# State-space layers over delta times x: four states by 32 channels on the partitions, exponents made by the matrix engine on four row strips

## The chip, the cores and the metric

One core of a Trainium2 chip runs the whole program in one launch. The metric is device microseconds of that core; the time before is 10161.0 us, the median of three runs (10157.07 to 10163.91 us). Engines are named as the profile names them: PE (TensorE, with its weight loads PEld), DVE (VectorE), ACT (ScalarE), POOL (GpSimd) and SP (SyncE, which only starts transfers here).

## The reference, cut to what matters

The program is a chain of stages: twelve bidirectional state-space layers, a convolutional attention, a graph attention, a mixture of experts over a graph, a slice attention, a second mixture of experts. The change touches the state-space layers alone. Each runs over a batch of 8, 1024 tokens and 64 channels, with 16 states:

```python
def _ssm(x, dbc_w, dtp_w, dtp_b, A_log, Dp):
    A = -jnp.exp(A_log)
    dbc = jnp.einsum('bld,ed->ble', x, dbc_w)
    delta, Bm, Cm = jnp.split(dbc, [DT_RANK, DT_RANK + D_STATE], axis=-1)
    delta = jax.nn.softplus(jnp.einsum('blr,dr->bld', delta, dtp_w) + dtp_b)
    dA = jnp.exp(delta[..., None] * A)
    dBu = delta[..., None] * Bm[:, :, None, :] * x[..., None]
    # over the tokens: h = dA_t * h + dBu_t;  y_t = sum over n of h[., n] * C_t[n]
    return y + x * Dp

def _block(x, p):          # xp: layer norm of x, then a 64x64 product and a bias
    z = jax.nn.silu(xp)
    x1 = _ssm(softplus(xp @ cfw + cfb), ...)             # tokens forward
    x2 = _ssm(softplus(reversed xp @ cbw + cbb), ...)    # tokens backward, turned back
    return x1 * z + x2 * z + skip
```

## The kernel before

`ssm_stage` (L52) runs 48 turns: 12 layers by 4 pairs of batch elements. In a turn the 128 partitions are 2 batch elements by 64 channels, and the free dimension is the 1024 tokens. A turn of pair p of one layer reads x of that pair as the turn four earlier left it, so that neighbouring turns don't depend on each other, and each turn prepares the next one's inputs while its own recurrences run.

The core of a turn is 32 units (`STEPS`), two directions by 16 states. A unit k is: B of the state copied to all partitions by PE (`copies`, L302) into one of two tiles `B_ps`; its product with delta*x on DVE in place (`input_part`, L616); the decay exp(delta*A) on ACT (`decay`, L455), with A as the scale per partition; the recurrence on DVE over 1024 tokens (`scan`, L630); the product with C on POOL (`output_part`, L535), C being fetched by SP from DRAM to all partitions, one row for 64 of them (`fetch`, L167); and an identity matmul that adds the product into `y_ps` on PE (`add_y`, L308). Four units of the 32 (`ASIDE`) take their input product on POOL instead (L541).

Around the units stand the steps that prepare the other direction and the next turn, given to fixed positions k: layer norm, the projection, two softplus inputs, two deltas, B and C rows. Each is a PE product into the one tile `pp` over both halves of the tokens (L207, L225, L231), read by ACT (L368 to L390, L413 to L431) before the next may overwrite it. A softplus is Abs, Relu, Exp, Ln on ACT (L368, L369, L374, L376) and an addition on POOL. Once a turn ACT loads the table for Silu and the old one again (L401 to L404). The turn ends with the gate on DVE (L636) and the update of x on POOL (L579). Each engine runs its list in the order in which it is written, and waits on counting semaphores.

Of the kernel before, what the change touches and what calls it, by code (L numbers as in the profile page):

```python
# [2 lines left out]
P = 128  # L3
B, C, H, W = 8, 64, 32, 32
L = H * W
# [12 lines left out]
W_C = W_BC + 96  # L18
W_DL = W_C + 32
W_DT = W_DL + P  # L20
V_G, V_LB, V_PB, V_CFB, V_CBB, V_DTB, V_D = range(W_DT + P, W_DT + P + 7)
V_ALOG = V_D + 1
W_COLS = V_ALOG + NST

# [27 lines left out]
def ssm_stage(nc, x_in, params, consts, selectors, c_rows, x_sb):  # L52

# [8 lines left out]
    STEPS = 2 * NST  # L66
    ASIDE = (5, 13, 21, 29)
    DEEP = 4
    PE_SHIFT, SHIFT, LATE = 3, 4, 3

    pe_s = Steps("xc var fold xp cf cb dt0 BC0 rest0 low0 dt1 BC1 rest1 D0 low1 D1")
    act_s = Steps("xc sq lnv rstd fold A_exp D A_neg xn xp cf_abs cf_relu cf_exp cf_ln cb_abs cb_relu cb_exp cb_ln "
                  "dt_abs0 dt_relu0 dt_exp0 dt_ln0 C_copy0 B_hi0 B_mid0 B_parts0 "
                  "dt_abs1 dt_relu1 dt_exp1 dt_ln1 C_copy1 B_hi1 z B_mid1 B_parts1")
    def inside(step):

        turn, k = step
        return turn * (STEPS - len(ASIDE)) + k - sum(m < k for m in ASIDE)

    def aside(turn, k):  # L80

        return turn * len(ASIDE) + sum(m < k for m in ASIDE)

    pool_s = Steps("xhat u0 u1 delta0 dx0 delta1 dx1")

    with ExitStack() as ctx:
# [6 lines left out]
        def some(name, shape, count=2):  # L93
            return [sb(f"{name}_{i}", shape) for i in range(count)]

        par = sb("par", [P, W_COLS])
        con = sb("con", [P, K_COLS])
        sel = sb("sel", [96, NST, P], bf16)
        minus = [sb(f"minus{i}", [96, 96], bf16) for i in range(2)]
        negA, next_negA = sb("negA", [P, NST]), sb("next_negA", [P, NST])  # L100
        w_dt, w_d = sb("w_dt", [P, P]), sb("w_d", [P, P])
        xc, sq, xp, z, gz = (sb(n, [P, L]) for n in ("xc", "sq", "xp", "z", "gz"))
        xn, rstd = xc, sq
        relu, soft = some("relu", [P, L]), some("soft", [P, L])
        start = sb("start", [P, 12])

        u, delta, dx = some("u", [P, L]), some("delta", [P, L]), some("dx", [P, L])
        Bpart = [sb(f"Bpart_{d}", [96, L], bf16) for d in range(2)]
        digit = sb("digit", [96, L], bf16)
        BCrow = some("BCrow", [4 * NST, L])  # L110
        drive = sb("drive", [P, L])
        dA, hst, hC, Cb = (some(n, [P, L], DEEP) for n in ("dA", "h", "hC", "Cb"))

        pp = ctx.enter_context(nc.psum_tensor("pp", [P, L], fp32))
        y_ps = ctx.enter_context(nc.psum_tensor("y_ps", [P, L], fp32))
        B_ps = [ctx.enter_context(nc.psum_tensor(f"B_ps{i}", [P, L], fp32)) for i in range(2)]

        loaded, par_loaded, a_ready, carried = (sem(n) for n in ("loaded", "par_loaded", "a_ready", "carried"))
        pe_done, act_done, pool_done = sem("pe_done"), sem("act_done"), sem("pool_done")
        b_ready, decay_ready, dbu_ready, scanned, prod_ready, y_added = (  # L120
            sem(n) for n in ("b_ready", "decay_ready", "dbu_ready", "scanned", "prod_ready", "y_added"))
        c_stored = [sem(f"c_stored{i}") for i in range(2)]
        c_here = [sem(f"c_here{i}") for i in range(DEEP)]
        gated, updated, sel_set = sem("gated"), sem("updated"), sem("sel_set")
        aside_here, aside_decay, aside_dbu = sem("aside_here"), sem("aside_decay"), sem("aside_dbu")

        halves = [slice(0, HALF), slice(HALF, L)]

        def vec(col):
            return par[:, col:col + 1]  # L130

# [6 lines left out]
        def dir_of(k):  # L138

            return (k % STEPS) // NST, k % NST  # L140

        def at(it, j):

            return (it, j) if j < STEPS else (it + 1, j - STEPS)

        with nc.Block() as block:
            @block.sync
            def _(sp):
                sp.dma_start(x_sb[:, :, :], x_in).then_inc(loaded, 16)
                sp.dma_start(con[:, :], consts).then_inc(loaded, 16)  # L150
                for half in range(2):
                    sp.dma_start(soft[half][0:96, :], selectors[:, half * L:(half + 1) * L]).then_inc(loaded, 16)
                sp.dma_start(par[:, :], params[0, :, :]).then_inc(par_loaded, 16)

                def store_rows(d, t):

                    sp.wait_ge(act_done, act_s.after(f"C_copy{d}", t))
                    sp.dma_start(c_rows[d, :, :], BCrow[d][:, :]).then_inc(c_stored[d], 16)

                def fetch(k, t):  # L160

                    d, n = dir_of(k)
                    if n == 0:
                        sp.wait_ge(c_stored[d], t * 16 + 16)
                    for i in range(2):
                        row = c_rows[d, (2 + i) * NST + n:(2 + i) * NST + n + 1, :].broadcast_to([C, L])
                        sp.dma_start(Cb[k % DEEP][i * C:(i + 1) * C, :], row).then_inc(c_here[k % DEEP], 16)  # L167

                def fetch_aside(k):

                    d, n = dir_of(k)
                    for i in range(2):
                        row = c_rows[d, i * NST + n:i * NST + n + 1, :].broadcast_to([C, L])
                        sp.dma_start(drive[i * C:(i + 1) * C, :], row).then_inc(aside_here, 16)

                def turn(t, last_turn):

                    for k in range(STEPS):
                        if k == 9:
                            store_rows(1, t)  # L180
                            if not last_turn:
                                sp.wait_ge(pe_done, pe_s.after("D1", t) - 1)
                                sp.dma_start(par[:, :], params[bass.ds((t + 1) // PAIRS, 1), :, :].rearrange("o p w -> (o p) w")
                                             ).then_inc(par_loaded, 16)
                        if k == 27 and not last_turn:
                            store_rows(0, t + 1)
                        if (k + 6) % STEPS in ASIDE and not (last_turn and k + 6 >= STEPS):
                            sp.wait_ge(scanned, t * STEPS + k - 1)
                            fetch_aside((k + 6) % STEPS)
                        if k + DEEP >= STEPS and last_turn:  # L190
                            continue
                        sp.wait_ge(prod_ready, t * STEPS + k + 1)
                        fetch((k + DEEP) % STEPS, t + (k + DEEP) // STEPS)

                store_rows(0, 0)
                for k in range(DEEP):
                    fetch(k, 0)
                fetch_aside(ASIDE[0])
                with sp.Fori(0, TURNS - 1) as it:
                    turn(it, False)  # L200
                turn(TURNS - 1, True)

            @block.tensor
            def _(pe):
                def product(lhsT, rhs, out=pp):
                    for hs in halves:
                        last = nc.tensor.matmul(out[0:lhsT.shape[1], hs], lhsT, rhs[:, hs], start=True, stop=True)  # L207
                    last.then_inc(pe_done, 1)

                def after_act(name, turn):  # L210
                    pe.wait_ge(act_done, act_s.after(name, turn))

                def after_pool(name, turn):
                    pe.wait_ge(pool_done, pool_s.after(name, turn))

                def skip_term(d):

                    for hs in halves:
                        last = nc.tensor.matmul(y_ps[:, hs], w_d[:, :], u[d][:, hs], start=False, stop=False)
                    last.then_inc(pe_done, 1)  # L220

                def rows(t, d):

                    for hs in halves:
                        last = nc.tensor.matmul(pp[:, hs], par[:, W_BC:W_BC + P], u[d][:, hs], start=True, stop=True)  # L225
                    last.then_inc(pe_done, 1)

                def take_off(i):

                    for hs in halves:  # L230
                        last = nc.tensor.matmul(pp[0:96, hs], minus[i][:, :], digit[:, hs], start=False, stop=True, skip_group_check=True)  # L231
                    last.then_inc(pe_done, 1)

                def prepare_backward(t, k):

                    if k == 1:
                        after_act("B_parts0", t)
                        after_pool("u1", t)
                        product(w_dt[:, :], u[1])
                    elif k == 3:  # L240
                        after_act("dt_relu1", t)
                        rows(t, 1)
# [3179 lines left out]
```

## Time and profile before

| | us |
|---|---|
| median of the runs | 10161.0 |
| span of the profiled execution | 10143.9 |
| PE busy | 8072.4 |
| DVE busy | 7637.6 |
| POOL busy | 6836.4 |
| ACT busy | 5145.0 |

The span is read against the median: the profiled execution is 17 us below the median, which is what lies around the first and the last instruction, with the scatter of the runs. The page's tenths of busy time show the state-space stage in slices 3 to 24 of 40: there DVE and POOL stand at 9 tenths, PE at 8, ACT at 6. The rest of the program has other engines in front and is not changed.

### The profile page before, as it was taken

Reading aid. Unit: us, or ns where it says so; the run is one execution under the profiler, and the core shown is the slowest. Engines: PE = TensorE matmul, PEld = TensorE weight load, DVE = VectorE, ACT = ScalarE, POOL = GpSimd, SP = SyncE. Lnnn points to the kernel's source line nnn. Section 1 sums busy time; section 2 is a strip of 40 time slices with the busy share of each in tenths; the row PEclk is TensorE's granted clock in tenths of the full one; section 3 lists DMA queues with packets and bytes.
Section 4 is the critical chain, followed back from the end, with each engine's and each line's share of the span. In section 5 each row is a group of like instructions: output and inputs, shape, how many; then the busy total and the mean of one; then the engine's idle time right before and its main releaser. Section 6 shows DMA issues by size and latency. Waiting matters only on the chain. (4 is left out here: it accounts for less than half of the span.)

```text
span 10143.9 us, 112154 instructions
## 1 busy us (share of the span) xinstructions
PE 8072.4 (80%) x34375; PEld 3940.3 (39%) x34375; DVE 7637.6 (75%) x6811; ACT 5145.0 (51%) x6135; POOL 6836.4 (67%) x3865
## 2 busy tenths in 40 slices
PE   0158888888888888888888879799969999984769
PEld 0123333333333333333333333233347777763522
DVE  8769999999999999999999963377735555544144
ACT  0046666666666666666666633277725544431123
POOL 0059999999999999999999973400047777763047
PEclk9679999999999999999999989699969999985579
DMA  0056666666666666666666650000022222210022
GB/s 10 0 135 180 179 177 176 181 175 180 180 175 177 177 183 176 179 180 177 178 177 183 176 115 1 11 1 1 1 32 27 29 27 27 27 23 6 0 72 89
DMA packets 386408, 1065.36 MB, mean 105 GB/s; under 512 B 106626, under 2 KB 130050, under 8 KB 383890
## 3 DMA queue, kind: packets, MB, share of 16 engines
q1 hardware_dynamic: 338994, 1044.56, 39.1%
q0 software_dynamic: 47136, 17.04, 3.7%
q8 instruction: 181, 2.97, 0.1%
q14 instruction: 97, 0.79, 0.0%
HBM read 996.37 MB, written 63.50 MB: 104 GB/s over the span
## 5 line engine op out<-in xcount | busy, mean ns | idle before, releaser
L535 POOL TENSOR_TENSOR hC<-h,Cb 128x1024 f32<-128x1024 f32 x1536 | 3603.7, 2360 | 431.6 <-DVE h L630 399.4
L630 DVE TENSOR_TENSOR_SCAN h<-dA,B_ps 128x1024 f32<-128x1024 f32 x1344 | 3073.4, 2287 | 156.3
L308 PE MATMUL y_ps<-hC,con 128*128 128x512 f32 x6144 | 2969.4, 606 | 80.7 <-DVE gz L636 80.3
L455 ACT ACTIVATE dA<-delta,negA 128x1024 f32<-128x1024 f32 x1344 | 1537.3, 1146 | 1199.8 <-DVE h L630 1199.1
L616 DVE TENSOR_TENSOR B_ps<-dx,B_ps 128x1024 f32<-128x1024 f32 x1344 | 1623.5, 1208 | 167.1 <-PE B_ps L302 167.1
L308 PEld LDWEIGHTS y_ps<-hC,con 128*128 128x128 f32 x6144 | 1185.5, 194 | 1143.9 <-issue 940.8
L2696 POOL DMA_INDIRECT g_got<-scratch_node,g_idx x1152 | 1147.6, 996 | 359.9 <-issue 350.8
L302 PE MATMUL B_ps<-Bpart,sel 96*128 96x512 bf16 x2688 | 827.1, 390 | 648.0 <-DVE h L630 645.9
L2746 PE MATMUL g_pick<-g_third,g_hot 128*128 128x256 bf16 x10752 | 1262.2, 274 | 0.0
L2746 PEld LDWEIGHTS g_pick<-g_third,g_hot 128*128 128x128 bf16 x10752 | 1020.7, 98 | 204.5 <-issue 81.4
L2792 ACT ACTIVATE g_hot<-g_fill 128x512 bf16<-128x512 f32 x896 | 486.0, 594 | 650.1 <-PE g_fill L2729 649.2
L302 PEld LDWEIGHTS B_ps<-Bpart,sel 96*128 96x128 bf16 x2688 | 209.7, 99 | 1526.3 <-DVE h L630 1233.9
L2857 DVE COPY_PREDICATED g_pick<-g_bits,g_pick 128x512 f32<-128x512 int32 (+3 forms) x896 | 368.8, 412 | 536.8 <-PE g_pick L2746 508.6
L2541 POOL DMA_INDIRECT scratch_place<-r_adst,start_idx x64 | 63.1, 985 | 905.7 <-DVE r_adst L2576 886.4
L1387 ACT ACTIVATE g_both<-g_ab 128x1024 f32<-128x1024 f32 x512 | 497.2, 1023 | 207.8 <-PE g_ab L1309 207.3
L1309 PE MATMUL g_ab<-g_query,g_key 32*128 32x512 f32 x2048 | 492.5, 627 | 9.5 <-ACT g_both L1387 9.1
L1445 DVE TENSOR_REDUCE g_mrow<-g_top 128x1 f32<-128x1024 f32 x256 | 313.6, 1225 | 232.4 <-PE g_top L1337 223.3
L541 POOL TENSOR_TENSOR drive<-dx,drive 128x1024 f32<-128x1024 f32 x192 | 453.5, 2362 | 1.0 <-DMA drive<-scratch_c_rows 1.0
L630 DVE TENSOR_TENSOR_SCAN h<-B_ps,drive 128x1024 f32<-128x1024 f32 x192 | 434.9, 2265 | 0.0
L368 ACT ACTIVATE soft<-pp,par 128x1024 f32<-128x1024 f32 x192 | 213.1, 1110 | 412.3 <-PE pp L207 412.3
L2172 PE MATMUL o_ps<-o_con,o_key 128*128 128x128 f32 x224 | 50.3, 417 | 451.4 <-DVE o_key L2225 370.0
L592 POOL MEMSET start<- 128x1 f32 x1 | 0.1, 99 | 574.2 <-DMA soft<-in_selectors 574.2
(500 smaller groups left out, 11608.9 us busy)
## 6 DMA issues: line engine op xcount, KB each, us to landing
Cb<-scratch_c_rows SPq DMA_DIRECT2D x3072, 256.0 KB, 4.0
drive<-scratch_c_rows SPq DMA_DIRECT2D x384, 256.0 KB, 5.2
eb_share<-scratch_gate_rows SPq DMA_DIRECT2D x128, 256.0 KB, 3.5
scratch_c_rows<-BCrow SPq DMA_DIRECT2D x96, 256.0 KB, 4.0
scratch_edge<-g_out SPq DMA_DIRECT2D x64, 384.0 KB, 2.3
par<-in_ssm SPq DMA_DIRECT2D x48, 395.5 KB, 5.0
g_got<-scratch_node,g_idx POOLq DMA_INDIRECT x1152
scratch_place<-s_zero SPq DMA_DIRECT2D x4, 1024.0 KB, 10.4
```

The source lines that it names most:

```text
L302: last = nc.tensor.matmul(B_ps[k % 2][:, hs], sel[:, n, :], Bpart[d][:, hs], start=True, stop=True)
L308: last = nc.tensor.matmul(y_ps[:, hs], con[:, K_ID:K_ID + P], hC[k % DEEP][:, hs], start=(k == 0), stop=(k == STEPS - 1))
L455: A(dA[k % DEEP][:, :], delta[d][:, :], ACT.Exp, scale=negA[:, n:n + 1]).then_inc(decay_ready, 1)
L535: G.tensor_tensor(hC[k % DEEP][:, :], hst[k % DEEP][:, :], Cb[k % DEEP][:, :], ALU.mult).then_inc(prod_ready, 1)
L541: G.tensor_tensor(drive[:, :], dx[dir_of(k)[0]][:, :], drive[:, :], ALU.mult).then_inc(aside_dbu, 1)
L616: V.tensor_tensor(B_ps[k % 2][:, :], dx[dir_of(k)[0]][:, :], B_ps[k % 2][:, :], ALU.mult).then_inc(dbu_ready, 1)
L630: V.tensor_tensor_scan(hst[k % DEEP][:, ::step], decayed[:, ::step], driven[:, ::step], 0.0, ALU.mult, ALU.add).then_inc(scanned, 1)
L1309: last = M(pair_ps[h][:, halves[branch]], key[p % 3][rows, j * P:(j + 1) * P], query[p % 3][rows, halves[half]], start=True, stop=True)
L1387: A(both[g % 2][:, h, :, :].rearrange("p a t -> p (a t)"), pair_ps[h][:, :], ACT.Exp).then_inc(exped, 1)
L2696: nc.gpsimd.indirect_dma_start(out=got[g][:, j, :], out_offset=None, in_=node_tbl, in_offset=Off(ap=idx[b % 2][:, at + j:at + j + 1], axis ...
L2746: last = nc.tensor.matmul(to, ones[:, q, v, k, :], third[part][:, v * RESTS:(v + 1) * RESTS, :].rearrange("p r f -> p (r f)"), start=(v == ...
L2792: A(hot[unit_no(c, u) % 2][:, q, half * 2:half * 2 + 2, :, :].rearrange("p v k e -> p (v k e)"), full("match", (c, u), half, q)[:, :], ACT ...
```

## The change

The recurrence is rewritten for g = h / (delta*x), so that the input is B alone and the decay is exp(delta*A + ln of delta*x one token back - ln of delta*x). That has these parts:

- The partitions of a unit are 4 states by 32 channels. A unit is one direction, one half of the tokens, four states (`jq`) and one batch element b; its free dimension is 2 halves of the channels by 512 tokens. There are again 32 units of 128x1024 in a turn. The second half of the tokens starts from the last column of the first.
- The exponent is made on PE: for a couple of units (both b) eight matmuls of 32 rows into the two 128x1024 tiles `ring`, each strip of 32 rows first with the rates, then with the difference of the logarithms `q` (`exponents`). ACT takes Exp from PSUM (`decay`). The two tiles of `ring` are all there are: the next couple's exponents wait until both have been read (`e_read`).
- B of a unit is one matmul of 512 columns, read by both scans of 512. The product L616 on DVE and the four on POOL (L541) are gone. POOL and ACT get new steps: two logarithms, two differences and a table of rates 128x512.
- C is fetched once for two units (4 transfers of 32 partitions a couple). Six products with C of 32 move from POOL to DVE (new `ASIDE`).
- The sum over states is four matmuls of 32 columns into `y_ps`, for two units at once, closed every 8 units; DVE multiplies the sum by delta*x (`scale_y`, 4 a turn), and PE adds forward, backward and skip terms (`combine`, jobs comb0, comb1).
- `pp` and `y_ps` are one bank, so each preparing step is now two jobs of 512 tokens with a position each (`front`, `back`), and each job waits until the one before it has been read (`begin`). z, gz and others lie in `t_sb`.

The order at a position k on PE and on ACT, and what each waits for:

```diff
+    front = {1: "rest1_0", 3: "rest1_1", 22: "rest0_0", 24: "rest0_1"}
+    back = {0: "BC1_0", 1: "low1_0", 2: "BC1_1", 3: "low1_1", 4: "xc_0", 5: "xc_1", 6: "comb0",
+            7: "var_0", 8: "var_1", 9: "fold", 10: "sk_0", 11: "sk_1", 12: "xp_0", 13: "xp_1",
+            14: "cf_0", 15: "cf_1", 16: "cb_0", 17: "cb_1", 19: "dt0_0", 20: "dt0_1",
+            21: "BC0_0", 22: "low0_0", 23: "BC0_1", 24: "low0_1", 25: "dt1_0", 26: "dt1_1", 30: "comb1"}
...
+                def begin(body, name, last):
+
+                    ge(pe, job_read, serial(body, name, last) - 1)
...
+                def exponents(t, c, opened=False):
...
+                    ge(pe, e_read, t * UNITS + 2 * c)
...
+                    for s in range(4):
+                        M(ring[s // 2][:, halves[s % 2]], rates[strip(s), jq * P:(jq + 1) * P], delta[d][strip(s), halves[half]],
+                          start=True, stop=False)
+                    for s in range(4):
+                        made = M(ring[s // 2][:, halves[s % 2]], stack[strip(s), :], q[d][strip(s), halves[half]],
+                                 start=False, stop=True)
+                        if s % 2 == 1:
+                            made.then_inc(e_made, 1)
...
+                    ge(pe, scanned, t * SCANS + 2 * (k - 2) + 2)
+                    M(B_ps[k % 2][:, :], sel[:, 2 * jq + b, :], Bpart[d][:, halves[half]], start=True, stop=True).then_inc(b_made, 1)
...
+                    for s in range(4):
+                        added = M(y_ps[strip(s), :], stack[:, 0:STRIP], hC[(2 * c + s // 2) % OUTS][:, halves[s % 2]],
+                                  start=c % 4 == 0, stop=c % 4 == 3)
...
+                    for k in range(UNITS):
+                        c = k // 2
+                        job(t, front.get(k), first, last)
+                        if not (last and k + 1 >= UNITS):
+                            inputs(t, k + 1, last)
+                        if k % 2 == 0:
+                            if c >= LATE:
+                                add_y(t, c - LATE)
+                            elif not first:
+                                add_y(t - 1, c - LATE + COUPLES)
+                        elif not (last and c + 2 >= COUPLES):
+                            exponents(t, c + 2)
+                        job(t, back.get(k), first, last)
...
+                    act.wait_ge(e_made, t * UNITS + k + 1)
+                    ge(act, scanned, t * SCANS + 2 * (k - DECAYS) + 2)
+                    A(dA[k % DECAYS][:, :], ring[k % 2][:, :], ACT.Exp, scale=-1.0).then_inc(e_read, 1)
...
+                    for k in range(UNITS):
+                        job(t, front.get(k), last)
+                        if not (last and k + 2 >= UNITS):
+                            decay(t, k + 2)
+                        job(t, back.get(k), last)
```

After `job(t, back.get(k), last)` ACT's list has, at some positions, work for the next turn that needs no PE product (`between`: the Exp and Ln of a softplus at 15, 17, 20 and 26, the Exp of the layer norm at 8, its scaling at 11, a logarithm at 25, the rates at 29) and `early` (a logarithm at 7, Silu with its two table loads at 9). On DVE:

```diff
+                    for dh in range(2):
+                        out = hst[k % STATES][:, halves[dh]]
+                        begin = 0.0 if k // GROUP % 2 == 0 else out[:, end:end + 1]
+                        V.tensor_tensor_scan(out[:, ::step], dA[k % DECAYS][:, halves[dh]][:, ::step],
+                                             B_ps[k % 2][:, ::step], begin, ALU.mult, ALU.add).then_inc(scanned, 1)
```

## Rows read from the trace of the kernel before

**Rows 1.** The page, part 1: span, and busy time of each engine.
```profile
span 10143.9 us, 112154 instructions
PE 8072.4 (80%) x34375; PEld 3940.3 (39%) x34375; DVE 7637.6 (75%) x6811; ACT 5145.0 (51%) x6135; POOL 6836.4 (67%) x3865
```

**Rows 2.** Windows: PE, PEld, DVE, ACT, POOL busy, then granted clock, DMA share, GB/s.
```profile
1200.00:1800.00 600.00, 508.62 (x1301) 212.17 (x1300) 568.55 (x331) 379.63 (x380) 553.13 (x244) 0.98 0.69 179
```

**Rows 3.** Groups by line and form, whole span: count, busy us, mean ns, idle before.
```profile
L535 POOL TENSOR_TENSOR hC<-h,Cb 128x1024 f32<-128x1024 f32 x1536 | 3603.7, 2360 | 431.6 <-DVE h L630 399.4
L630 DVE TENSOR_TENSOR_SCAN h<-dA,B_ps 128x1024 f32<-128x1024 f32 x1344 | 3073.4, 2287 | 156.3
...
L616 DVE TENSOR_TENSOR B_ps<-dx,B_ps 128x1024 f32<-128x1024 f32 x1344 | 1623.5, 1208 | 167.1 <-PE B_ps L302 167.1
...
L455 ACT ACTIVATE dA<-delta,negA 128x1024 f32<-128x1024 f32 x1344 | 1537.3, 1146 | 1199.8 <-DVE h L630 1199.1
```

**Rows 4.** The gate's line: durations min/median/max, first and last start in us.
```profile
L636 DVE TENSOR_TENSOR gz<-z,y_ps x48: 1211/1211/1222, 745.7 to 5959.4; 128x1024 f32<-128x1024 f32 x48
```

**Rows 5.** Groups of DVE and ACT that size the new operations, whole span.
```profile
L2905 DVE TENSOR_TENSOR_SCAN g_O<-g_R,g_X 128x660 f32<-128x660 f32 x64 | 98.0, 1531 | 2.2
...
L1387 ACT ACTIVATE g_both<-g_ab 128x1024 f32<-128x1024 f32 x512 | 497.2, 1023 | 207.8 <-PE g_ab L1309 207.3 <-DVE g_E L1438 0.5
...
L376 ACT ACTIVATE soft<-soft,con 128x1024 f32<-128x1024 f32 x192 | 220.9, 1150 | 6.3
...
L401 ACT ACT_TABLE_LOAD x48 | 61.6, 1283 | 0.9
...
L1410 ACT ACTIVATE g_key<-g_side,g_con 128x512 f32<-128x512 f32 x32 | 22.0, 688 | 48.2 <-PE g_side L1355 48.2
...
L1411 ACT ACTIVATE g_plain<-g_side 128x512 f32<-128x512 f32 x32 | 18.9, 590 | 0.0
```

**Rows 6.** PE in order of time, graph attention: start, us, tile rows*columns, count.
```profile
6901.39 0.70 PE L1337 MATMUL g_top<-g_plain,g_key 32*128 32x512 f32 x2
6901.40 0.70 PE L1309 MATMUL g_ab<-g_query,g_key 32*128 32x512 f32 x2
6901.92 0.59 PE L1337 MATMUL g_top<-g_plain,g_key 32*128 32x512 f32 x2
6901.94 1.44 PE L1309 MATMUL g_ab<-g_query,g_key 32*128 32x512 f32 x6
6903.31 1.06 PE L1323 MATMUL g_sum<-g_E,g_val 128*32 128x512 f32 x8
6904.30 0.70 PE L1337 MATMUL g_top<-g_plain,g_key 32*128 32x512 f32 x2
```

**Rows 7.** PE and ACT in order of time, one turn: whole products and a hand-over.
```profile
2471.74 1.02 PE L207 MATMUL pp<-xp,par 128*128 128x512 f32 x2
...
2494.57 0.60 PE L231 MATMUL pp<-digit,minus 96*96 96x512 bf16 x2
...
2495.20 1.02 ACT L386 ACTIVATE digit<-pp 96x1024 bf16<-96x1024 f32 x1 [1.45 <-PE pp L231]
```

**Rows 8.** The same stretch of PE: a short pause, a longer one, and what follows each.
```profile
2475.79 0.60 PE L302 MATMUL B_ps<-Bpart,sel 96*128 96x512 bf16 x2 [1.31 <-DVE h L630]
2476.23 1.88 PE L308 MATMUL y_ps<-hC,con 128*128 128x512 f32 x4
2480.73 3.53 PE L207 MATMUL pp<-u,w_dt 128*128 128x512 f32 x4 [2.62 <-POOL u L527]
```

**Rows 9.** Windows, columns as in Rows 2: the first preparation, and the product after the pause.
```profile
580.00:620.00 40.00, 22.19 (x29) 7.07 (x30) 0.00 (x0) 21.73 (x24) 11.71 (x5) 0.59 0.03 7
...
2480.00:2487.00 7.00, 6.27 (x13) 2.58 (x14) 3.44 (x3) 3.33 (x4) 7.00 (x4) 0.76 0.55 155
```

**Rows 10.** PE in order of time in the first preparation.
```profile
590.78 3.78 PE L207 MATMUL pp<-xc,par 128*128 128x512 f32 x4 [4.06 <-ACT xc L428]
```

More of the change, by code:

```diff
@@ L65, in ssm_stage, with serial, after, inside @@
     TURNS = LAYERS * PAIRS
[L66 to L84, printed above, removed]
+    UNITS = 2 * NST
+    COUPLES = UNITS // 2
+    SCANS = 2 * UNITS
+    GROUP = 8
+    GROUPS = UNITS // GROUP
+    DECAYS, STATES, OUTS, ROWS = 4, 8, 4, 4
+    LATE = 3
+    ASIDE = (3, 6, 15, 17, 20, 24)
+    front = {1: "rest1_0", 3: "rest1_1", 22: "rest0_0", 24: "rest0_1"}
+    back = {0: "BC1_0", 1: "low1_0", 2: "BC1_1", 3: "low1_1", 4: "xc_0", 5: "xc_1", 6: "comb0",
[3 rows of a table added]
+    everything = [jobs[k] for k in range(UNITS) for jobs in (front, back) if k in jobs]
+    own_jobs = [n for n in everything if n[:2] in ("sk", "co") or n[:-2] in ("BC1", "rest1", "low1")]
+    opening = [n for n in everything if n not in own_jobs]
+    FULL = len(everything)
+    def serial(body, name, last=False):
+        if isinstance(body, int) and body < 0:
+            return opening.index(name) + 1
+        i = (own_jobs if last else everything).index(name)
+        missing = isinstance(body, int) and body == 0 and i < everything.index("comb0")
+        return body * FULL + len(opening) + i + (1 if missing else 0)
+    class Ahead(Steps):
+        def after(self, name, turn):
+            return turn * len(self.names) + self.names.index(name) + 1
+    act_a = Ahead("rstd xn w_d cf_exp cf_ln cb_exp cb_ln dt0_exp dt0_ln lr0 dt1_exp dt1_ln rates")
+    act_e = Ahead("lr1 z")
+    pool_a = Ahead("xhat u0 u1 delta0 dx0 q0 delta1")
+    pool_e = Ahead("dx1 q1")
+    def inside(t, k):
+        return t * (UNITS - len(ASIDE)) + k + 1 - sum(m < k for m in ASIDE)
+    def aside(t, k):
+        return t * len(ASIDE) + 1 + sum(m < k for m in ASIDE)
     with ExitStack() as ctx:
@@ L101, in ssm_stage @@
+        rates = sb("rates", [P, QUADS * P])
         w_dt, w_d = sb("w_dt", [P, P]), sb("w_d", [P, P])
-        xc, sq, xp, z, gz = (sb(n, [P, L]) for n in ("xc", "sq", "xp", "z", "gz"))
+        xc, sq, xp = (sb(n, [P, L]) for n in ("xc", "sq", "xp"))
         xn, rstd = xc, sq
[L104 to L108, printed above, removed]
@@ new lines, in ssm_stage @@
+        u, delta, dx, q = some("u", [P, L]), some("delta", [P, L]), some("dx", [P, L]), some("q", [P, L])
+        lr = sb("lr", [P, L + 2])
+        rows = some("rows", [P, L])
+        Bpart = [sb(f"Bpart_{d}", [PARTS, L], bf16) for d in range(2)]
+        digit = sb("digit", [PARTS, HALF], bf16)
+        dA, hst, hC, Cb = (some(n, [P, L], count) for n, count in (("dA", DECAYS), ("h", STATES), ("hC", OUTS), ("Cb", ROWS)))
+        pp = ctx.enter_context(nc.psum_tensor("pp", [P, HALF], fp32))
@@ L176, in turn @@
[L176 to L193, printed above, removed]
@@ L204, in _ @@
             def _(pe):
[L205 to L214, printed above, removed]
@@ L345, in _, with job @@
-                for k in range(STEPS - LATE, STEPS):
-                    pe.wait_ge(prod_ready, (TURNS - 1) * STEPS + k + 1)
-                    add_y(k)
+                    elif name[:3] == "dt1":
+                        pe.wait_ge(pool_ahead, pool_a.after("u1", t))
+                        product(w_dt[:, :], u[1][:, in_half(name)])
+                def job(t, name, first, last):
+                    if name is None:
+                        return
+                    if name in opening:
+                        if not last:
+                            ahead(t + 1, name)
+                    elif not (first and name == "comb0"):
+                        own(t, name, last)
@@ new lines, in _ @@
+                pe.wait_ge(loaded, 64)
+                pe.wait_ge(sel_set, 3)
+                for name in opening:
+                    ahead(0, name)
+                for c in range(2):
+                    exponents(0, c)
+                inputs(0, 0, False)
+                turn(0, True, False)
+                with pe.Fori(1, TURNS - 1) as it:
+                    turn(it, False, False)
+                turn(TURNS - 1, False, True)
+                for c in range(COUPLES - LATE, COUPLES):
+                    add_y(TURNS - 1, c)
@@ new lines, in job, with turn @@
+                def job(t, name, last):
+                    if name is None or name[:4] == "comb":
+                        return
+                    if name in opening:
+                        if not last:
+                            ahead(t + 1, name)
+                    else:
+                        own(t, name, last)
+                def turn(t, first, last):
+                    for k in range(UNITS):
[3 more added lines that the diff above has]
+                        job(t, back.get(k), last)
+                        early(t, k, first, last)
+                        if not last:
+                            between(t + 1, k)
@@ L508, in _ @@
+                for k in range(UNITS):
+                    for jobs in (front, back):
+                        if jobs.get(k) in opening:
+                            ahead(0, jobs[k])
+                    between(0, k)
+                for k in range(2):
+                    decay(0, k)
+                turn(0, True, False)
+                with act.Fori(1, TURNS - 1) as it:
+                    turn(it, False, False)
+                turn(TURNS - 1, False, True)
             @block.gpsimd
@@ new lines, in turn @@
+                def turn(t, first, last):
+                    for k in range(UNITS):
+                        if k not in ASIDE:
+                            output_part(t, k)
+                        early(t, k, first, last)
+                        if not last:
+                            ahead(t + 1, k)
+                G.memset(lr[:, :], 0.0).then_inc(pads_set, 1)
+                for k in range(UNITS):
+                    ahead(0, k)
+                turn(0, True, False)
+                with pool.Fori(1, TURNS - 1) as it:
+                    turn(it, False, False)
@@ new lines, in gate, with turn @@
+                def gate(half):
+                    V.tensor_tensor(gz[:, halves[half]], z[:, halves[half]], pp[:, :], ALU.mult).then_inc(job_read, 1)
+                def turn(t, first, last):
+                    for k in range(UNITS):
+                        scan(t, k)
+                        if k - 3 in ASIDE:
+                            output_aside(t, k - 3)
+                        if k == 4 and not first:
+                            scale_y(t - 1, 3)
+                        elif k == 7 and not first:
+                            dve.wait_ge(job_made, serial(t, "comb0", last))
+                            gate(0)
+                        elif k in (12, 20, 28):
+                            scale_y(t, (k - 12) // GROUP)
+                        elif k == 31:
+                            dve.wait_ge(job_made, serial(t, "comb1", last))
+                            dve.wait_ge(act_early, act_e.after("z", t))
+                            if not first:
+                                dve.wait_ge(updated, t)
+                            gate(1)
```

781 lines of the change are left out of this document (371 added, 410 removed).

## The prediction, made before the result was known

> **What bounds the kernel now.** I read the page first, for the span and the busy time of each engine [rows 1], then the windows of busy time inside the state-space stage [rows 2], then the groups by line [rows 3], and last the stretches in order of time. The stage is one pattern repeated 48 times. The gate's line gives its period: (5959.4 - 745.7) / 47 = 110.9 us a turn [rows 4]. In a window of 600 us DVE is busy 568.6 us, or 95% [rows 2]. The groups say with what: 28 units of a scan (2.29 us) and a product (1.21), four with the scan alone, and a gate, 28 x 3.50 + 4 x 2.29 + 1.2 = 108.4 us of the 110.9 [rows 3]. POOL is next, ACT waits for the scans (1199 us before L455 [rows 3]). So DVE's work sets the period, and whatever else happens in the turn is hidden behind it.
>
> **DVE and POOL after the change.** The product L616 goes, 28 x 1.21 = 33.9 us a turn. The scans become 64 of 512 columns. No row has that length; the scans of 660 and 1024 columns [rows 5, 3] lie 2.08 ns a column apart, which gives 1531 - 148 x 2.08 = 1223 ns, 78.3 us a turn (the bounds are half of a long one, 1.14, and the 660 row, 1.53). Six products of 1024 (1.21 each, 7.3 us) and six of 512 (under 0.7 each, 4.2) come on. DVE's sum is 89.8 us. POOL keeps 26 of 32 output products, loses the four input products and has ten others (normalisation, two u, two delta, two dx, two q, update): 36 x 2.36 = 85.0 us [rows 3]. By these two the turn would fall to some 92 us. The question is what takes DVE's place.
>
> **PE's new pieces.** A float32 matmul of 512 columns on the full array shows as two records; two of them take 1.88 us and one alone 1.02 [rows 8, 7], so 0.94 in a row. A bf16 one of 96 rows is 0.30 in a row [rows 7], 0.35 to 0.4 alone. For strips of 32 rows the graph attention has the pattern: from 6901.39 to 6903.31 PE runs six such matmuls, the first four on four strips at once, the last two on two strips, and the time is 1.92 us, that of two full matmuls one behind the other [rows 6]. So strips do run together, and a couple's eight exponent matmuls, two on each strip, cost about 1.92 us until the next kind may start, 2.0 until the result is there. The first two of those four rounds, with all four strips at work, start 0.53 us apart instead of 0.43: if that held for all rounds it would be 2.2. Four matmuls of 32 columns took 0.99 us, switch to the row strips included (6903.31 to 6904.30), against 3.76 for the sum over a couple before. PE's own sum is 16 x 1.92 + 16 x 1.0 + 32 x 0.3 + 28 full products x 0.94 + 8 x 0.35 = 85 us, not a bound in itself.
>
> The Trainium skill (TensorE: Matmul & The Clock Gate, section Measured speedup vs the span model) gives 3.07 times, not 4, for four row tiles of 512 columns. By that, an estimate, the eight would take 8 x 0.94 / 3.07 = 2.45 us and the turn would be 16 x 0.5 = 8 us longer; these rows show no such loss over the two rounds with four strips, only 0.1 us, so I stay with 1.92.
>
> **ACT's list.** Its instructions in a turn: 32 decays from PSUM at 1.02 (the row of the same form) = 32.7; 20 halves with a bias at 0.69 = 13.8; 22 plain halves at 0.59 = 13.0; 13 of 1024 columns from SBUF between 1.02 and 1.15, say 1.1, = 14.3; two table loads 2.6; three small ones 1.2 [rows 5]. The sum is 77.6 us, under DVE's. But ACT has to wait for PE in a way that it did not before, and this is where I see the end of the turn.
>
> **The loop between ACT and PE.** `ring` holds one couple. At an odd position k, PE may start the exponents of the couple after next only when ACT has read unit k+2 (`e_read`), which ACT does at the same position k. Behind the exponents PE has its back job of k, and ACT, in order too, waits for that job before its next decay, though that decay's exponents are there. So in each couple these stand one behind the other: decay, even job, decay, hand-over, exponents, odd job's product, odd job's reading, and whatever ACT has behind it. A hand-over is 0.03 to 0.05 us (2494.57 + 0.60 to 2495.20 [rows 7]). Example, from the reading of xp_1 to that of cf_1: xp_1 0.69, wait for cf_0 until 2.30 after the start (B 0.3, sum over states 1.0, product 1.0), its reading 1.27, decay 1.0, hand-over, exponents and cf_1's product 3.0, together 7.6 us. DVE's share of a couple is 89.8 / 16 = 5.6. The scans can't help: the decay of a unit and its B lie behind this loop, and buffers of four decays don't shorten a loop that closes every couple.
>
> What ACT waits in a turn, added up: 16 couples x 2.07 for the exponents with their hand-overs = 33.1. The odd job's product behind them: 8 full ones x 0.95 = 7.6 (positions 5, 13 to 25), low1 2 x 0.35 = 0.7, fold 0.5, sk_1 with two products 1.9, var_0, which stands behind comb0 and the gate on DVE, 2.3, comb1 before position 31, 2.2; together 15.2. At even positions and in front jobs, where PE's answer isn't hidden by a decay: BC1_0 1.2, BC1_1 0.7, xc_0 0.7, cf_0 0.6, dt0_1 0.1, four rest products 0.4 each; together 4.9. Sum 53.2 us. A turn is 77.6 + 53.2 = 130.8 us at full clock, against 110.9. DVE, at 89.8 of 130.8, would stand idle for a third of the turn. POOL's delays have room: a product of C is wanted by PE four positions, some 15 us, after it may start.
>
> **PE's clock.** PE will have more pauses than now. In the rows a pause of 2.62 us is followed by a product of 3.53 us instead of 1.88 [rows 8], with the granted clock at 0.76 in the 7 us around it [rows 9], which is part 1.2 and part 2.4 GHz; a pause of 1.31 us just before is followed by records of full speed (0.60, then 1.88). In my timeline of a turn PE pauses for 3 us or more at six places, where ACT has long work of its own: positions 8 and 9 (Exp, Silu and tables), 15, 17, 20 and 26 (Exp and Ln). What follows each is exponents, on the path. Six times 3.53 - 1.88 = 1.65 us is 9.9 us. Nothing, if the clock holds, and more, if shorter pauses of 2 us count too, are the bounds. I take the six: 140.7 us.
>
> **The sum.** 47 turns x (140.7 - 110.9) = +1401 us. The last turn prepares nothing and runs about 25 us shorter than now, since ACT then has few jobs and DVE less to do. The opening preparation runs at half rate now (3.78 us a product [rows 10], clock 0.59 [rows 9]), and gets the second delta, a logarithm, a difference and the first exponents (7.6 of products and readings at that rate, 2.2 of Exp and Ln, 2.4 of POOL; 1.2 and 2.4; 4: some 20 us) and twice as many hand-overs: some +30. Fetching C once for two units halves the traffic (DMA 0.69 busy [rows 2]), and costs or gives nothing, since POOL waits for the scans, not for C [rows 3]. Net +1405 us: the span goes from 10143.9 to about 11550, the runs, 17 us above it, from 10161 to 11570.
>
> **The rivals.**
> 1. The same loop at full clock: PE is used 85 of 131 us, and pauses may fall so that the clock holds. 130.8 us a turn, 10161 + 47 x 19.9 + 5 = 11,100. For it: the clock is 0.98 now [rows 2]. Against: the pause of 2.62 us.
> 2. The clock stays down through most of the turn, since every couple has a pause of 1.5 us or more. Then exponents take 3.85, jobs 1.9: 16 x 1.95 + 13 x 0.95 + 5 = +48 on 130.8, 179 us a turn, about 13,350. For it: the first preparation, products with pauses of 2 to 4 us between, ran at half rate throughout [rows 9, 10]. Cases between this and mine fill 12,000 to 13,300.
> The Trainium skill (TensorE: Matmul & The Clock Gate, section HAM oscillation) describes this rival as a kernel whose every tile starts at the low clock because a wait precedes each. The trace bears it out for the opening, not for the running turn.
> 3. Faster: PE's answers don't stand in ACT's way. The place is the hand-over at odd positions; if the waits of a turn stay under 110.9 - 77.6 = 33.3 us, instead of 53.2, the change gains, and with all of them hidden DVE binds: 89.8 plus the 2.5 us that it idles now, 92.3 us a turn, 47 x 18.6 = 874 us, so 9,300; with half hidden, no gain. For it: all four engines sum to under 90 us. Against: no order of the lists lets ACT pass its own wait.
> 4. The strips don't run together here (same rates tile, other banks than in the rows): eight in a row are 7.5 us, 16 x 5.6 = +90 us a turn, over 15,000. Only this would mean that the change doesn't do what it says.
>
> **How the numbers follow.** Chances: forecast 0.45 (turn 134 to 150 us, 11,250 to 12,000); rival 1 0.25 (turn 123 to 134, from 10,730, its low end with 0.1 us less for every ACT instruction that follows another directly); rival 2 and what lies between 0.14; rival 3 0.13; rival 4 0.03. The range 10,730 to 12,400 takes the first two and part of the third, some 0.77. A measurement of this kernel can tell 0.2% from no change. Slower by over 0.2%: 0.45 + 0.25 + 0.14 + 0.03 = 0.87; faster 0.12 and within 0.2% 0.01, out of rival 3.
>
> **What would show it.** In the new profile: L-lines of the gates should be some 140 us apart from turn to turn; DVE busy near 65% in the stage, with its idle time ended by ACT's decays or by B; ACT idle before its jobs, ended by PE, in all some 50 us a turn; a group of exponent matmuls whose busy time is near 1.9 us a couple; granted clock about 0.9 in the stage. The forecast is wrong if DVE stays above 90% busy, if ACT's idle time is under 33 us a turn, or if the odd jobs come less than 3 us after the decay before them.

## The result, and the profile after

The changed kernel takes 11813.75 us (median; 11793.07 to 11842.05), the kernel before, run beside it, 10159.03 us: a ratio of 1.1633, 95% interval 1.1614 to 1.1652. It is slower, by 1655 us, where +1409 was forecast (11570); the result lies inside the range of 10730 to 12400.

The page of the changed kernel, its parts 1 and 2 (the tenths in 40 slices of the span):

```profile
span 11791.3 us, 141133 instructions
...
PE 8602.3 (73%) x46087; PEld 3568.3 (30%) x46087; DVE 6852.8 (58%) x7530; ACT 5255.3 (45%) x7189; POOL 5988.6 (51%) x3431
...
DVE  8646666666666666666666666633775555552334
ACT  0054554545455544555554445322764355442124
POOL 0045555555555555555555555534001777776027
PEclk9578888888888888888888888887997899996569
```

Against [rows 1] DVE has lost 785 us of work and POOL 848, as the change means them to, and the span is 1647 us longer: in the stage DVE fell from 9 tenths to 6, POOL to 5, ACT to 5, and no engine is full. The windows (PE, PEld, DVE, ACT, POOL, then granted clock, DMA, GB/s), and Silu's table load, which comes once a turn:

```profile
1200.00:1800.00 600.00, 426.49 (x1978) 127.33 (x1982) 368.46 (x314) 301.87 (x382) 349.27 (x148) 0.87 0.23 64
```
```profile
L546 ACT ACT_TABLE_LOAD  x48: 1283/1283/1283, 692.9 to 7497.7; - x48
```

The period is (7497.7 - 692.9) / 47 = 144.8 us a turn, where [rows 4] gave 110.9; DVE is busy for 61% of it ([rows 2]: 95%), and the granted clock is 0.87 (0.98). The groups, with the idle time before them and what ended it:

```profile
L602 POOL TENSOR_TENSOR hC<-h,Cb 128x1024 f32<-128x1024 f32 x1248 | 3008.1, 2427 | 2688.4 <-PE y_ps L313 2678.1
L691 DVE TENSOR_TENSOR_SCAN h<-dA,B_ps 128x512 f32<-128x512 f32 x1536 | 1772.2, 1203 | 1365.9 <-PE B_ps L304 1182.4
...
L691 DVE TENSOR_TENSOR_SCAN h<-dA,h,B_ps 128x512 f32<-128x512 f32 x1536 | 1858.2, 1261 | 495.6 <-PE B_ps L304 431.2
L428 ACT ACTIVATE dA<-ring 128x1024 f32<-128x1024 f32 x1536 | 1540.5, 1017 | 539.1 <-PE ring L289 528.3
...
L699 DVE TENSOR_TENSOR hC<-h,Cb 128x1024 f32<-128x1024 f32 x288 | 514.4, 1786 | 0.0
```

Before, POOL's products and ACT's decays waited for DVE's scans [rows 3]. Now the scans wait for B from PE (L304), POOL for PE's sum, the decays for PE's exponents. Below are the waits between engines (who, for whom: us in total, times, longest): PE waits for ACT's decays, and ACT for PE's jobs.

```profile
PEld ring L286 <- ACT dA L428: 1846.3, 575, 5.7
DVE h L691 <- PE B_ps L304: 1613.7, 586, 109.2
PE ring L286 <- ACT dA L428: 1591.3, 618, 4.9
...
ACT dA L428 <- PE ring L289: 528.3, 152, 5.5
ACT rows L448 <- PE pp L267: 516.0, 191, 6.0
ACT sq L433 <- PE pp L267: 490.4, 191, 4.9
```

PE and ACT are each other's last wait, and neither is full: that is the loop. One couple in order of time, positions 24 and 25 (start, us, what, idle before; weight loads left out):

```profile
3093.73 1.01 ACT L428 ACTIVATE dA<-ring 128x1024 f32<-128x1024 f32 x1
...
3094.80 1.14 PE L286 MATMUL ring<-delta,rates 32*128 32x512 f32 x8 [1.38 <-ACT dA L428]
3095.76 1.04 PE L289 MATMUL ring<-q,stk 32*128 32x512 f32 x8
3096.73 1.13 PE L267 MATMUL pp<-u,w_dt 128*128 128x512 f32 x2
3097.69 0.38 PE L304 MATMUL B_ps<-Bpart,sel 96*128 96x512 bf16 x1
3097.97 0.69 ACT L433 ACTIVATE soft<-pp,par 128x512 f32<-128x512 f32 x1 [3.22 <-PE pp L267]
3098.00 1.06 PE L313 MATMUL y_ps<-hC,stk 128*32 128x512 f32 x8
3098.20 2.45 DVE L691 TENSOR_TENSOR_SCAN h<-dA,h,B_ps 128x512 f32<-128x512 f32 x2 [1.42 <-PE B_ps L304]
```

The decay ends at 3094.74, the exponents begin at 3094.80 and take until 3096.73, the odd job (a half of dt1, L267) follows them, and ACT, idle for 3.22 us, reads it at 3097.97; it could have started the next decay at 3096.8, but its list has the job first. B stands behind the same pieces, so that DVE idles too. The eight exponent matmuls take 1.93 us, the time of the six on strips in [rows 6]; eight full matmuls in a row would take 8 x 0.94 = 7.5 us. They do run four at a time. By the factor 3.07 that the Trainium skill gives (TensorE: Matmul & The Clock Gate, section Measured speedup vs the span model) they would take 2.45 us, an estimate; the trace doesn't agree here, it shows a factor of 7.5 / 1.93 = 3.9.

### The profile page after: what moved, and what is told of

The parts are those of the page before. It is cut to its first block and busy times, and to the rows that moved or that the text cites. A ratio compares the mean times of both kernels' runs of the same rounds, so it can differ in the third digit from the quotient of the medians.

```text
span 11791.3 us, 141133 instructions
## 1 busy us (share of the span) xinstructions
PE 8602.3 (73%) x46087; PEld 3568.3 (30%) x46087; DVE 6852.8 (58%) x7530; ACT 5255.3 (45%) x7189; POOL 5988.6 (51%) x3431
## 5 line engine op out<-in xcount | busy, mean ns | idle before, releaser
L602 POOL TENSOR_TENSOR hC<-h,Cb 128x1024 f32<-128x1024 f32 x1248 | 3008.1, 2427 | 2688.4 <-PE y_ps L313 2678.1
L691 DVE TENSOR_TENSOR_SCAN h<-dA,B_ps 128x512 f32<-128x512 f32 x1536 | 1772.2, 1203 | 1365.9 <-PE B_ps L304 1182.4
L286 PE MATMUL ring<-delta,rates 32*128 32x512 f32 x6144 | 1109.2, 797 | 1635.5 <-ACT dA L428 1591.3
L691 DVE TENSOR_TENSOR_SCAN h<-dA,h,B_ps 128x512 f32<-128x512 f32 x1536 | 1858.2, 1261 | 495.6 <-PE B_ps L304 431.2
L428 ACT ACTIVATE dA<-ring 128x1024 f32<-128x1024 f32 x1536 | 1540.5, 1017 | 539.1 <-PE ring L289 528.3
L289 PE MATMUL ring<-q,stk 32*128 32x512 f32 x6144 | 1152.3, 828 | 0.0
L313 PE MATMUL y_ps<-hC,stk 128*32 128x512 f32 x6144 | 847.5, 625 | 4.1 <-POOL hC L602 4.1
L304 PE MATMUL B_ps<-Bpart,sel 96*128 96x512 bf16 x1536 | 615.8, 401 | 23.5 <-DVE h L691 23.3
L289 PEld LDWEIGHTS ring<-q,stk 32*128 32x128 f32 x6144 | 415.0, 245 | 484.9 <-issue 484.9
L699 DVE TENSOR_TENSOR hC<-h,Cb 128x1024 f32<-128x1024 f32 x288 | 514.4, 1786 | 0.0
L1414 PE MATMUL g_top<-g_plain,g_key 32*128 32x512 f32 x1024 | 313.6, 690 | 71.3 <-DVE g_mrow L1522 69.4
## 6 DMA issues: line engine op xcount, KB each, us to landing
g_tgt<-scratch_place SPq DMA_DIRECT2D x1, 4096.0 KB, 15.4
```

The costliest lines, as they stand in the source:

```text
L286: M(ring[s // 2][:, halves[s % 2]], rates[strip(s), jq * P:(jq + 1) * P], delta[d][strip(s), halves[half]], start=True, stop=False)
L289: made = M(ring[s // 2][:, halves[s % 2]], stack[strip(s), :], q[d][strip(s), halves[half]], start=False, stop=True)
L304: M(B_ps[k % 2][:, :], sel[:, 2 * jq + b, :], Bpart[d][:, halves[half]], start=True, stop=True).then_inc(b_made, 1)
L313: added = M(y_ps[strip(s), :], stack[:, 0:STRIP], hC[(2 * c + s // 2) % OUTS][:, halves[s % 2]], start=c % 4 == 0, stop=c % 4 == 3)
L428: A(dA[k % DECAYS][:, :], ring[k % 2][:, :], ACT.Exp, scale=-1.0).then_inc(e_read, 1)
L602: G.tensor_tensor(in_two(hC[k % OUTS]), in_two(hst[k % STATES]), spread(k), ALU.mult).then_inc(prod_ready, 1)
```

## The experiments

All with the changed kernel as their base. The kernel before ran beside each group, and ratios are to it.

**The odd job ahead of the exponents.** If the loop sets the period, its order is what costs.

```diff
-                        elif not (last and c + 2 >= COUPLES):
-                            exponents(t, c + 2)
-                        job(t, back.get(k), first, last)
+                        if k % 2 == 1:
+                            job(t, back.get(k), first, last)
+                            if not (last and c + 2 >= COUPLES):
+                                exponents(t, c + 2)
+                        else:
+                            job(t, back.get(k), first, last)
```

> The changed kernel with one order altered on PE: at odd positions the back job is issued ahead of the exponents, not behind them. My theory (the period of 144.8 us is the loop ACT decay, exponents, odd job, ACT reading): the odd job's product and its reading, and the Exp and Ln behind them, then run beside the exponents. Of the waits of a turn some 16 us for exponents and 5 at even positions are left on top of ACT's 77.6 us, 98.5 us at full clock; with some 5 us for slow clock about 104 us a turn, so 11814 - 47 x 41 = about 9890 us (9700 to 10300), faster than the kernel before the change. Rival (B's wait on DVE, that is PE's whole list with its scans, sets the period): the order of two pieces on PE changes nothing in their sum, so 11814 within 300 us.

Measured: 10481.71 us, ratio 1.0327 (1.031 to 1.0344), clock in the stage 0.93. No work has gone, and 1332 us have: PE's list as a sum, and DVE's, are out as the cause. The granted clock rose with the order, from 0.87 to 0.93; what of the 1332 us came by that was not taken apart. But the expected 9890 was 590 us too low. The period is (6204.8 - 680.0) / 47 = 117.5 us, not 104. ACT's waits, over the whole span, and one stretch of its rows say where it lies:

```profile
ACT dA L431 <- PE ring L289: 967.5, 485, 5.5
...
ACT sq L486 <- PE pp L267: 248.2, 96, 4.0
```
```profile
3044.22 1.02 ACT L431 ACTIVATE dA<-ring 128x1024 f32<-128x1024 f32 x1 [0.28 <-PE ring L289]
...
3046.52 0.69 ACT L490 ACTIVATE xp<-pp,par 128x512 f32<-128x512 f32 x1 [1.28 <-PE pp L267]
3047.11 0.39 ACT L525 ACTIVATE w_d<-con,par 128x128 f32<-128x128 f32 x1
3047.40 1.01 ACT L431 ACTIVATE dA<-ring 128x1024 f32<-128x1024 f32 x1
```

Waits for exponents are 967.5 / 48 = 20.2 us a turn, where 16 were expected, but ACT's waits for jobs come to some 24, where 5 were. Two causes show in the rows of a turn. The even job stands behind exponents, B and sum over states, and ACT waits 1.28 us for it at six positions; in the sum for the changed kernel that wait was partly hidden by the odd job's reading, and this was carried over. And the two halves of `sq` (L486) cost 248.2 / 48 = 5.2 us a turn, most of it for var_0, which stands behind comb0 and the gate on DVE.

**The clock alone.** B's matmul is repeated before its signal, into the same bank, where PE paused; nothing else changes.

```diff
+    WARM = {10: 9, 12: 9, 14: 5, 18: 14, 20: 13, 22: 14, 28: 17, 4: 2, 6: 4}
...
+                    for i in range(WARM.get(k, 0)):
+                        M(B_ps[k % 2][:, :], sel[:, 2 * jq + b, :], Bpart[d][:, halves[half]], start=True, stop=True)
```

> The changed kernel with idempotent repeats of the bf16 B matmul (2 to 17 of them, about 0.22 us each) at the nine odd positions where PE pauses before the exponents, so that no pause is over about 1.4 us. My theory: the exponents and jobs behind the pauses then run at 2.4 GHz, which gives back what the slow clock costs on the loop, 144.8 - 130.8 = 14 us a turn by my sum at full clock; the granted clock in the stage goes from 0.87 to over 0.95, and the time to 11814 - 47 x 12 = about 11250 us (11100 to 11450). Rival (PE's rate is not on the path, DVE and its waits for B are): the repeats only delay B, so 11814 or up to 500 us more.

Measured: 11168.26 us, ratio 1.101 (1.0992 to 1.1029). The window of the stage (columns as above) has the clock at 0.98 instead of 0.87:

```profile
1500.00:5500.00 4000.00, 3303.37 (x17218) 1084.29 (x17217) 2696.49 (x2298) 2202.03 (x2786) 2569.29 (x1090) 0.98 0.24 70
```

The period is (6887.9 - 687.4) / 47 = 131.9 us: 87 more matmuls a turn, and 12.9 us less time. That is the loop at nearly full clock, forecast at 130.8 for full clock, and the price of the slow clock, forecast at 9.9. The 12.9 us are what the repeats gave back, not all of it: in some turns a stretch at half rate is left.

```profile
3087.39 1.18 PE L287 MATMUL ring<-delta,rates 32*128 32x512 f32 x8 [2.05 <-ACT dA L431]
3088.36 1.92 PE L290 MATMUL ring<-q,stk 32*128 32x512 f32 x8
3090.20 1.90 PE L268 MATMUL pp<-xp,par 128*128 128x512 f32 x2
```

**POOL takes all 32 products with C** (`ASIDE = ()`). A test of DVE and POOL.

> The changed kernel with the six products with C that DVE took given back to POOL (POOL makes all 32). My theory: neither DVE nor POOL is in the loop that sets the period; POOL's list is then 42 x 2.4 = 101 us of 144.8, so the time stays at 11814 within 0.5%. Rival (DVE, whose products with two operands in SBUF take 1.79 us instead of the 1.21 that I used, is on the path): 6 x 1.79 x 47 = 500 us faster, 11310. Rival (POOL is on the path through the sum over states): 6 x 2.43 x 47 = 680 us slower, 12500.

Measured: 11808.8 us, ratio 1.1631 (1.1612 to 1.1651), the same as the changed kernel's 1.1633. DVE's busy time fell by 484 us, POOL's rose by 567, and the time stayed: neither is on the loop. A gain from DVE and a loss from POOL that cancel would give the same; `job_first`, which leaves both lists as they are, speaks against it.

**One round of the strips less.** The four matmuls of the rates are left out, so that the decay lacks its factor exp(delta*A) and the output is not the reference's.

```diff
-                    for s in range(4):
-                        M(ring[s // 2][:, halves[s % 2]], rates[strip(s), jq * P:(jq + 1) * P], delta[d][strip(s), halves[half]],
-                          start=True, stop=False)
...
-                                 start=False, stop=True)
+                                 start=True, stop=True)
```

> The changed kernel without the four matmuls of the rates in each couple's exponents, so the decay lacks its factor exp(delta*A) and only the difference of logarithms is left: half of PE's work for the exponents. My theory: the exponents stand on the loop once a couple, so each couple is shorter by the 0.96 us of one round of four strips at full clock and up to 1.9 at half: 15 to 24 us a turn, 11814 - 47 x 18 = about 10970 us (10700 to 11110). Rival (DVE with its wait for B, or POOL, binds): less than a third of that, over 11550.

Measured: 11068.37 us, ratio 1.091, the period (6779.0 - 690.6) / 47 = 129.5 us, 15.3 less. Sixteen couples at 0.96 us each would be 15.4: the exponents' time passes into the turn in full. The value lies at the low end of the 15 to 24 us expected (18 was the middle), as if half-rate stretches gave nothing extra. The clock is 0.86; that shorter work leaves longer pauses would explain it, but was not shown.

**Even jobs first too.** The jobs at both parities go ahead of sum and exponents, except comb0 (position 6) and var_0 (7), which stay behind them; comb1 goes from position 30 to 31, behind the exponents.

```diff
+    BEHIND = (6, 7, 31)
...
+                        if k not in BEHIND:
+                            job(t, back.get(k), first, last)
                         if k % 2 == 0:
...
+                        if k in BEHIND:
+                            job(t, back.get(k), first, last)
```

> job_first (period 117.3 us) with three more changes of order on PE: at even positions the back job stands ahead of the sum over states too, comb1 stands at position 31 behind the exponents instead of at 30 between two couples' exponents, and var_0, which has to wait for the gate, stands behind the exponents of position 7 again. My theory: ACT's 1.28 us waits for the even job fall to about 0.3 at ten positions (10 us), the 2.8 us of comb1 leave the way between two couples' exponents, and the exponents of position 7 no longer wait for the gate (about 2 us); some 14 us a turn, so 103 us and 10482 - 47 x 14 = about 9820 us (9650 to 10050), faster than the kernel before the change. Rival (DVE, with its 91 us busy a turn and its waits for B and for the sums, binds now): the sum over states comes later and with it the products of POOL, 10400 to 10600.

Measured: 10193.51 us, ratio 1.0034 (1.0023 to 1.0045), the period (5902.3 - 681.3) / 47 = 111.1 us. It gained 6.4 us of the 14 expected, and the time lies above the expected 9650 to 10050. At position 7 (start, us, what, idle before):

```profile
3011.77 0.66 DVE L717 TENSOR_TENSOR t_sb<-t_sb,pp 128x512 f32<-128x512 f32 x1
```
```profile
3012.48 1.13 PE L268 MATMUL pp<-sq,con 128*128 128x512 f32 x2 [1.50 <-DVE t_sb L717]
```
```profile
3013.65 0.69 ACT L487 ACTIVATE sq<-pp,con 128x512 f32<-128x512 f32 x1 [6.85 <-PE pp L268]
```

ACT waits 6.85 us for var_0, whose bank the gate on DVE frees only at 3012.43: a hand-over through DVE that the order on PE can't shorten.

**The same with the clock kept**: `WARM = {10: 5, 12: 6, 18: 8, 20: 8, 22: 9, 28: 9}`.

> jobs_first with 5 to 9 idempotent repeats of the B matmul at six odd positions where ACT has long work of its own. If half-rate stretches still cost what they did (granted clock 0.93 in the stage of job_first, 7% of 117 us at half rate, up to 4 us a turn on the loop), it is 100 to 200 us faster than jobs_first. If PE's list is nearly full by then, the repeats (45 x 0.22 = 10 us a turn) are late themselves and the time is up to 300 us longer.

Measured: 10015.87 us, ratio 0.9866 (0.9851 to 0.9881), 178 us less than without, clock 1.00 in the stage, period 107.5 us.

**The gate one unit earlier** (`elif k == 6 and not first` instead of 7, on DVE), in the kernel of the last run.

> jobs_first_clock (period 107.5 us) with DVE's gate of the first half behind the scan of position 6 instead of 7, so that pp is read, and var_0 made, one unit of scans earlier. In jobs_first DVE was free for the gate at 3009.6 us and made it at 3011.77, while PE waited for it. My theory (what is left of the loop runs through this hand-over): about 2 us a turn, 10016 - 47 x 2 = about 9920 us (9870 to 9980). Rival (the loop has its end elsewhere, in POOL's normalisation or in the tables at position 9): within 0.2% of 10016.

Measured: 9941.8 us, ratio 0.9792 (0.9778 to 0.9805), period (5661.3 - 683.3) / 47 = 105.9 us: 1.6 us a turn for a gate moved by one place, near the 2 expected. The hand-over was on the loop of that kernel.

**And all products on POOL** (`ASIDE = ()` in the kernel of the last run).

> gate_early with all 32 products with C on POOL. In the changed kernel this move made no difference, since 145 us a turn had room for both. Now the turn has some 106 us, POOL's list would be 42 x 2.36 = 99 us, and DVE's six products, which take 2.1 to 3.1 us beside POOL instead of 1.2, would be gone from DVE. If POOL binds through its bursts, some 2 to 6 us a turn slower than gate_early (100 to 300 us); if DVE's six slow products were on the path, up to 300 us faster.

Measured: 9931.85 us, ratio 0.9783 (0.977 to 0.9797). That is 10 us, 0.1%, below the run before it (9924.96 to 9937.15 against 9936.62 to 9944.92), far less than the 100 to 300 us either way that one of the two on the loop would have meant. POOL is busy 91% of the stage then, DVE 74%.

So the recurrence of the change, with other orders on PE and DVE and a PE kept busy, is 2.1% faster than the kernel before. Other orders or repeats in the kernel before were not tried; its clock is 0.98 as it is [rows 2].

## Why the prediction was right, and where it was off

The loop was named, and the runs show it: an order alone was worth 1332 us, with what clock it gave back, the exponents' time passes to the turn one to one, and moving work between DVE and POOL passes next to nothing. ACT's idle time, which was to be some 50 us a turn (53.2 in the sum, and 9.9 more for the clock), is 144.8 less 72.6 of work, 72.2 us: 528.3 / 48 = 11 before decays, for exponents, the rest before jobs. The terms of the sum:

- DVE's and POOL's lists. Scans of 512: 1203 ns, and 1261 with an initial value from the tile, against 1223. Products on DVE 1786 ns on average against 1210: off by 48%, and without effect, since `no_aside` shows them off the path. DVE's busy share is 61%, 65% was forecast.
- The loop at full clock: 130.8 us forecast, 131.9 with the clock held at 0.98. That these are so near is in part luck, as inside two errors cancel. ACT's work is 2202 / 4000 x 131.9 = 72.6 us a turn there, not 77.6: halves that follow each other overlap by some 0.1 us. Its waits are then 59.3 us, not 53.2, by many small differences: the odd job's wait is 3.15 to 3.32 us in the rows, 3.02 in the sum, a wait for exponents alone 2.17, 2.07 in the sum, and what is left of the slow clock lies in them too. The longest waits came out as summed: var_0's, with the gate between, 4.38 us against 2.07 + 2.3, comb1's 4.34 against 2.07 + 2.2, sk_1's 4.00 against 2.07 + 1.9.
- The clock. This is the term that moved the result most: 9.9 us forecast, at least 144.8 - 131.9 = 12.9 measured. The prediction counted six places with pauses of 3 us or more and took 2 us as harmless. In the rows below the product that follows the exponents after a pause of 2.80 us is slow as well, and a pause of 1.94 us has slow exponents too. At the same place one turn later (3178.98) the same pause of 1.94 us has none, so the length of the pause alone does not settle it:

```profile
3023.27 1.29 PE L286 MATMUL ring<-delta,rates 32*128 32x512 f32 x8 [2.80 <-ACT dA L428]
3024.31 1.95 PE L289 MATMUL ring<-q,stk 32*128 32x512 f32 x8
3026.19 1.78 PE L335 MATMUL pp<-u,w_d 128*128 128x512 f32 x2
...
3033.93 1.70 PE L286 MATMUL ring<-delta,rates 32*128 32x512 f32 x8 [1.94 <-ACT dA L428]
3035.38 1.96 PE L289 MATMUL ring<-q,stk 32*128 32x512 f32 x8
```
```profile
3178.98 1.14 PE L286 MATMUL ring<-delta,rates 32*128 32x512 f32 x8 [1.94 <-ACT dA L428]
3179.94 1.04 PE L289 MATMUL ring<-q,stk 32*128 32x512 f32 x8
```

- The opening: +28 us (first scan at 652.7 us, before 624.5), +30 forecast.
- The last turn, forecast 25 us shorter. It was not: from the first scan to the last update of x the stage is 6935.6 us against 5338.7 before, 1597 more, and 47 x 33.9 = 1593 of that are the full turns. Why the last one gained nothing was not tried.
- Outside the stage the span is 22 us longer, in stages with no edit. This too was left open.

Together 47 x 4.1 = 193 us for the turn, 29 for the last turn, 22 outside and -2 for the opening make 242 of the 244 us between forecast and result.

Of the rivals, full clock (11100) is what `keep_clock` became, 11168, so the distance between the two cases was the clock's. The half-rate rival (179 us a turn) is out by the period of 144.8, and the one of strips in sequence by the 1.93 us of eight exponent matmuls. The faster rival had the right place: the hand-over at odd positions, though its order had to be written anew for it. The argument against it, that no order of the lists lets ACT pass its own wait, did not hold: `job_first` leaves ACT's list as it is, and PE's order takes most of that wait away.

## What to carry to other kernels

Four engines that each sum to 78 to 90 us a turn don't make a turn of 90: where two of them hand a buffer back and forth once per step, and it has no second copy, add up the way round the loop, with the order of each in-order list, before adding up loads. In such a loop put the short job that the other engine waits for ahead of the long one that it doesn't need yet; here that, with the clock that came back with it, was 11% of the program. And price PE's pauses with the loop: what stands behind a pause is the piece that everybody waits for, and here it often ran at half rate after pauses of 2 us and more. Price it as a range, since the same pause cost something in one turn and nothing in the next.

## What the runs showed of the hardware

DVE and POOL stand in each other's way when a DVE product has both operands in SBUF. The same product of 1024 columns takes 1.20 us where POOL is idle (first row below). In the next rows (start, us) it starts inside a subtraction of POOL, and POOL's next product starts inside it:

```profile
673.45 1.20 DVE L699 TENSOR_TENSOR hC<-h,Cb 128x1024 f32<-128x1024 f32 x1
...
3100.35 1.89 POOL L651 TENSOR_TENSOR q<-lr 128x1024 f32<-128x1024 f32 x1 [2.72 <-ACT lr L444]
3100.57 2.75 DVE L699 TENSOR_TENSOR hC<-h,Cb 128x1024 f32<-128x1024 f32 x1
...
3102.20 3.34 POOL L602 TENSOR_TENSOR hC<-h,Cb 128x1024 f32<-128x1024 f32 x1
```

POOL's first ends at 3102.24, and DVE's at 3103.32, 1.08 later; POOL's second ends at 3105.54, 2.22 after DVE's. It looks as if each did its work only once the other was through. Products with one operand in PSUM did not show it (1208 ns beside a busy POOL [rows 3]). The Trainium skill (SBUF — State Buffer, section Who interferes with whom) has DVE and GpSimd share a pair of ports under a lock, which the loser waits for in full; the trace agrees with that.

POOL's difference of two slices of one tile took 1.89 us where its products of two tiles take 2.36. What makes it shorter was not tried.
